# Layer 1's context transposes and key products, moved from the front of the expert part into layer 0's drain

**Profile.** How to read it: one execution, slowest core, us unless ns; L and a number is a source line. 1 busy time by engine, 2 the same in 40 slices (tenths; PEclk the granted TensorE clock), 3 DMA queues, 4 the chain that set the end, 5 groups by cost and what they waited for, 6 DMA issues and landing times.

```text
span 481.9 us, 9589 instructions
## 1 busy us (share of the span) xinstructions
PE 377.4 (78%) x3069; PEld 246.0 (51%) x3069; DVE 358.9 (74%) x1191; ACT 269.2 (56%) x542; POOL 157.9 (33%) x343
## 2 busy tenths in 40 slices
PE   2776999999997468999627789999999843982547
PEld 1543666666654247989602246666665421431147
DVE  7786999999944464574276799999999353798882
ACT  3362777767775146234211267777777822598950
POOL 2552432475441569100173326453433010000000
PEclk9996999999999559999955599999999975996959
DMA  6363444243220022164215012221110000000002
GB/s 198 102 222 108 140 123 117 81 122 110 66 64 7 11 78 60 42 224 160 66 45 142 12 36 80 80 60 52 49 49 4 3 1 1 1 0 0 0 1 87
DMA packets 53381, 33.75 MB, mean 70 GB/s; under 512 B 4924, under 2 KB 50236, under 8 KB 53332
## 3 DMA queue, kind: packets, MB, share of 16 engines
q1 hardware_dynamic: 49132, 29.51, 20.5%
q0 software_dynamic: 1024, 2.10, 1.4%
q10 hardware_dynamic: 3176, 1.54, 1.1%
HBM read 15.86 MB, written 10.09 MB: 54 GB/s over the span
## 4 chain that ended last, share of the span: by engine, by line
PE 57%; DVE 15%; issue 10%; ACT 7%; DMA 4%; POOL 3%; ACTq 2%; SPq 1%; DVEq 0%; POOLq 0%
PE ps L931 11%; PE ps L898 10%; PE ps L918 9%; PE ps L1198 4%; PE ps L1189 4%; DVE mx L820 4%; PE ps L1438 3%; PE ps L1422 3%; DMA qstack<-mt 2%; DVE am L1328 2%; PE ps L970 2%; PE ps L1017 1%; PE ps L956 1%; DVE kstack L1346 1%; PE ps L947 1%
## 5 line engine op out<-in xcount | busy, mean ns | idle before, releaser
L820 DVE TENSOR_REDUCE mx<-ps 128x2 f32<-128x512 f32 x256 | 172.6, 681 | 22.4 <-PE ps L918 22.0
L664 ACT ACTIVATE ex<-ps 128x512 f32<-128x512 f32 x256 | 137.7, 603 | 26.0 <-PE ps L898 24.3
L918 PE MATMUL ps<-kstack,qstack 122*128 122x256 bf16 x512 | 90.3, 293 | 5.7 <-DVE mx L820 4.4
L898 PE MATMUL ps<-qstack,kstack 128*128 128x256 bf16 x512 | 79.8, 277 | 9.4 <-DMA qstack<-mt 6.4
L931 PE MATMUL ps<-ex,vpad 128*32 128x256 f32 x1024 | 68.5, 385 | 0.1
L918 PEld LDWEIGHTS ps<-kstack,qstack 122*128 122x128 bf16 x512 | 46.0, 102 | 30.9 <-DVE mx L820 21.6
L898 PEld LDWEIGHTS ps<-qstack,kstack 128*128 128x128 bf16 x512 | 45.9, 99 | 28.2 <-ACT ex L664 11.5
L931 PEld LDWEIGHTS ps<-ex,vpad 128*32 128x32 f32 x1024 | 26.7, 109 | 24.8 <-issue 10.7
L604 POOL DMA_INDIRECT ctxt<-ys_d,gslot x16 | 15.7, 979 | 49.0 <-DMA ys_d<-on 45.2
L1411 PE MATMUL ps<-c,w3t 128*128 128x512 f32 x48 | 23.6, 648 | 10.3 <-ACT w L1303 10.3
L611 POOL TENSOR_SCALAR xn<-x,nw,nmr 128x128 f32<-128x128 f32 x32 | 14.2, 451 | 50.4 <-DVE nmr L773 43.1
(11 more groups left out here) (202 smaller groups left out, 648.4 us busy)
## 6 DMA issues: line engine op xcount, KB each, us to landing
qstack<-qparts SPq DMA_DIRECT2D x94, 64.0 KB, 2.3
kstack<-kd SPq DMA_DIRECT2D x30, 192.0 KB, 3.0
w<-in_L_ffn_W SPq DMA_DIRECT2D x16, 256.0 KB
kd<-c SPq DMA_DIRECT2D x6, 512.0 KB, 2.8
kd<-c SPq DMA_DIRECT2D x6, 384.0 KB, 3.7
ot<-xs_d SPq DMA_DIRECT2D x23, 64.0 KB, 1.8
ys_d<-on SPq DMA_DIRECT2D x23, 64.0 KB, 1.7
out<-x SPq DMA_DIRECT2D x4, 256.0 KB, 2.2
```

The lines of the kernel that those rows point to most:

```text
L664: C.activation(ex[:, n % 4, r, :, :], st_bank[u % 3][:, :].rearrange("p (k q) -> p k q", k=2), ACT.Exp, scale=ISQ).then_inc(sm("exp_done"), 1)
L820: V.reduce_max(mx[:, n % 2, :, r, p], a_bank[u % 3][:, :].rearrange("q (t k) -> q t k", t=2), AX.X).then_inc(sm("red_done"), 1)
L898: last = T.matmul(st_bank[u % 3][:, S * t:S * t + S], kstack[:, b % RING, r, s, P * t:P * t + P], qstack[:, b % RING, s, :], start=(t == 0 ...
L918: last = T.matmul(a_bank[u % 3][:, S * t:S * t + S], qstack[0:MROW, n % RING, p, P * t:P * t + P], kstack[0:MROW, n % RING, r, p, :], star ...
```

**Starting point.**

| what | before |
|---|---|
| time, median of 3 runs | 482.21 us (482.04 to 483.21) |
| the profiled execution: time, span | 483.92 us, 481.9 us |
| PE, DVE, ACT, POOL busy, share of the span | 78%, 74%, 56%, 33% |
| granted TensorE clock, 150 to 156 us | 1.00 |
| granted TensorE clock, 157 to 180 us | 0.50 in each stretch read |
| granted TensorE clock, 181 to 182 us | 1.00 |
| load of a token tile (ot<-xs_d), issue to landing | 1.8 us median |

**Reference program.**

```python
x = x + attn0(layernorm(x), c, c)          # 16 heads of 8, no K/V projection
x = x + moe(layernorm(x))                  # router, top expert of 8 per token, gelu
# layer 1's attention: keys and values depend on c alone
K = (c @ W_K + b_K).reshape(B, L, H, dk)
V = (c @ W_V + b_V).reshape(B, L, H, dk)
x = x + attn1(layernorm(x) @ W_Q + b_Q, K, V) @ W_O + b_O
x = x + ffn_quantized(layernorm(x))
```

**Change tried.** The transposes move behind the value product of step (8, 1) of layer 0, the four copies of the transposes go into ScalarE's steps (8, 2) and (8, 3), two in each, and one key product with its two copies goes into each of the steps (8, 4) to (8, 7). The wait ahead of the transposes is now for the last reduction of the maxima of scores.

```diff
-        def keys1_pe(pe):
-
-            pe.wait_ge(*upto("exp_done", 0, 16 * B))
+        def turn1_pe(pe):
             for c in range(4):
                 for t in range(4):
                     last = T.transpose(ps[c][:, P * t:P * t + P], ctxt[:, 4 * c + t, :], ident[:, :])
                 last.then_inc(sm("p_ct"), 1)
-            pe.wait_ge(sm("ld_w"), 16 * 9)
-            for c in range(4):
-                pe.wait_ge(sm("a_ct"), c + 1)
-                T.matmul(ps[c][:, :], wk[:, :], ctx_t[:, 512 * c:512 * c + 512], start=True, stop=True).then_inc(sm("p_k", 1), 1)
...
+        def keys1_pe(pe, c):
+            if c == 0:
+                pe.wait_ge(sm("ld_w"), 16 * 9)
+            pe.wait_ge(sm("a_ct"), c + 1)
+            T.matmul(ps[c][:, :], wk[:, :], ctx_t[:, 512 * c:512 * c + 512], start=True, stop=True).then_inc(sm("p_k", 1), 1)
+
+        def turn1_act(act, c):
+            act.wait_ge(sm("p_ct"), c + 1)
+            C.copy(ctx_t[:, 512 * c:512 * c + 512], ps[c][:, :]).then_inc(sm("a_ct"), 1)
+
+        def keys1_act(act, c):
+            if c == 0:
+                act.wait_ge(sm("ld_w"), 16 * 9)
+                act.wait_ge(sm("kd_stored", 0), 16 * SLOTS)
+            act.wait_ge(sm("p_k", 1), c + 1)
+            for dst in (kr[:, 512 * c:512 * c + 512], kp[:, 0, 512 * c:512 * c + 512]):
+                C.activation(dst, ps[c][:, :], ACT.Identity, bias=bqk[:, 1:2]).then_inc(sm("a_k", 1), 1)
...
+                if L == 0 and b == B and s in (2, 3):
+                    turn1_act(act, 2 * s - 4)
+                    turn1_act(act, 2 * s - 3)
+                if L == 0 and b == B and s in (4, 5, 6, 7):
+                    keys1_act(act, s - 4)
...
+                if L == 0 and (b, s) == (B, 1):
+                    pe.wait_ge(*upto("red_done", 0, 16 * B))
+                    turn1_pe(pe)
...
+                if L == 0 and b == B and s in (4, 5, 6, 7):
+                    keys1_pe(pe, s - 4)
...
-            keys1_act(act)
...
-            keys1_pe(pe)
```

**Outcome.** Run time went up by 0.97%.

The changed kernel takes 487.53 us (median of 4 runs, 486.47 to 489.5) against 482.49 us before (4 runs, 482.04 to 483.21): 1.0097 times as long, 95% interval 1.0068 to 1.0126. The profiled execution took 489.5 us, span 487.4 us (before: 483.92 and 481.9).

The account below looks back on a forecast made before the run. The prediction saw no throughput bound at the seam between layer 0's attention and the experts, but a serial chain across TensorE, ScalarE, VectorE and GpSimd. 482.2 - 2.2 + 4.4 + 2.6 = 487.0 us, range 483.7 to 489.5.

Parts of the forecast that it names:

- the 16 transposes lie on the chain for 1.8 us: Drain, before the router product: context transposes add 1.8 us at full clock, half of the 3.67 us at half clock.
- the four copies on none of it: Drain, ScalarE: the four copies of the transposes fit into its waits.
- the next batch's copy on ScalarE moves from 161.52 to between 165.5 and 167: Drain: ScalarE owes eight evictions, 4.8 us, before this copy, with only some 3 us of wait there.
- the drain loses 4.4 us: Drain: the rest moves with the next batch's copy, 3.5 to 5.4 us lost, likeliest 4.4.
- two of the four key products at half clock: Drain, after the output projection: key products, which took 5.5 us from 176.64 before, two of them at half clock.
- 2.2 us won at the first expert product: Front of the experts: the first product can start near 182.2 instead of 184.45.
- one load, one transpose and one copy: Front: first tile's load, issued at 179.77, needs 1.8 us; a transpose and copy then lead to the product near 182.2.
- 2.6 us lost because TensorE, idle for 10 us, starts the experts at half clock: Start of the experts: first 4 to 8 us at half speed cost 2 to 4 us, say 2.6.
- The three terms: Whole kernel: 2.2 us won at the first expert product, 4.4 lost in the drain, 2.6 lost to the clock.

**Why the prediction was right in direction and size, and where its terms missed.**

The main cause of the longer time is that the block (context transposes, key products and their evictions) stands in the drain's serial chain. Run again, the changed kernel took 488.75 us, and 484.58 us on the same chip with the context transposes and key products left out: 4.2 us. In the trace the drain, from the transposes of step (8, 0) to the last product of the router's ranking, goes from 19.23 us to 23.82 and 23.48 in two traces, and to 18.70 with the work left out. The wait at the expert part's front, from which the work came, had hidden it: leaving the work out altogether gave 1.002 of the kernel before (0.9994 to 1.0046), and 1.0015 (0.9991 to 1.004) with 64 unused transposes in the empty wait, which had TensorE's clock at 1.00 at the first expert product.

- Forecast: the 16 transposes lie on the chain for 1.8 us, the four copies on none of it. So it was: 1.90 us on the chain, and ScalarE waited 1.40 us behind the first pair of copies.
- Forecast: the next batch's copy on ScalarE moves from 161.52 to between 165.5 and 167, and the drain loses 4.4 us. It came at 165.56, and the drain lost 4.6 and 4.3 us in two traces. (The range of the copy is 4.0 to 5.5 us behind 161.52, not the 3.5 to 5.4 us that the forecast set beside it.) ScalarE's eight evictions ended last there, and without them TensorE's products would have: with the evictions alone moved to the expert part's front the copy waited for TensorE, and the drain took 21.18 us, against 22.47 in a trace with the evictions in the drain and products of the same 3.60 us. The forecast took two of the four key products at half clock, and that varied: in the trace with the clock at 1.00 through the products the drain lost 3.2 us (22.47), and 4.6 and 4.3 where it fell to 0.50 around them.
- Forecast: 2.2 us won at the first expert product. This term failed. In two traces 1.4 and 1.3 us were won at the first product. The forecast took one load, one transpose and one copy as the way to it. But TensorE's stream has the second tile's transpose ahead of that product, so the second load decides. The chain shows it: that load landed at 186.43, its transpose ran at 186.47, and the product at 186.95. The first tile's transpose had run at 185.47. And even the 1.4 us did not last: from the last product of the ranking to the last expert product the kernel before took 65.08 us, and with the front empty of the block and the clock held at 1.00 by unused transposes it took 64.81 and 65.20 us. Part of this is seen: in the first of these two traces the fourth tile's product, which starts 0.10 us after VectorE's copy of its weights in both kernels, starts 5.52 us behind the first product instead of 4.90, since that copy took 1.68 us instead of 1.02.
- Forecast: 2.6 us lost because TensorE, idle for 10 us, starts the experts at half clock. The state came as forecast, though the idling only kept it: the clock had fallen to 0.50 at about 168 us, in the drain. It stayed there until nearly 192 us, and groups of eight products took 1.71 us instead of 0.89 to 0.95. The Trainium skill, "TensorE: Matmul & The Clock Gate", section "What's actually happening", says that the throttled clock is the default and that activity releases it; the trace agrees, with 0.50 through the wait and 1.00 from 192 us. The size is near, as far as traces tell: the stretch from the first to the last expert product grew by 3.6 and 3.1 us from 51.56. With 64 unused transposes in the wait and the clock at 1.00 it was 52.61 us, 1.05 us above before, which leaves 2.0 to 2.5 us to the clock; the 1.05 us nearly undo what the front had won. In whole-kernel times the term isn't confirmed: with those transposes in the wait the changed kernel stood at 1.0111 in one timing and, on another chip, 1.0054, and without them at 1.0113.
- Forecast: 487.0 us. Measured: 487.53. That the two are so near is partly luck. The three terms were to add up to 4.8 us; in the two traces drain, front and experts add up to 6.8 and 6.0 us. The parts ahead of the change and behind the experts, for which no term stood, were together 1.3 and 1.6 us shorter than in the one trace of the kernel before.

What stays open: what the half clock at the experts' start costs the whole kernel, since executions differ by more than its 2 us, why VectorE's weight copy took longer, and where the remaining 0.4 us of the 1.05 arise.

**What to carry to other kernels.**

An engine's wait in a drain isn't free room when it is a link of a serial chain. Only what fits into that one wait, on each engine in turn, is hidden; here 4.74 us of evictions met 4.42 us of wait, with the products to be done first. Ask of the place a block leaves as well what it costs there. Here the block ran beside the last scatters and the first tiles' loads and put off the first product by only 1.4 us, of which nothing was seen at the last; moved, it left TensorE a wait of 10.64 us and a clock at 0.50. A gain at the start of a pipeline counts only if it is still there at the end, so it is to be followed to the last product. When the start of a pipeline is to be costed, follow the engine's own order up to the operation: here the second tile's transpose, not the first, stood ahead of the first product.

**What the runs showed of the hardware that was not expected.**

The same four key products at the same place in the drain took 4.67 and 5.30 us in two traces of the changed kernel, and 3.60 us with the evictions moved or the front filled. The granted clock differed around them: in the first trace of the changed kernel it was 0.50 from 158 to 161 us and 1.00 from 162, with the evictions moved 1.00 throughout from 155 to 164. The section "What's actually happening" of "TensorE: Matmul & The Clock Gate" in the Trainium skill calls the point of the rise variable from run to run. The traces agree: in the two of the changed kernel, whose first expert products start at 186.74 and 187.02 us, the clock reached 1.00 at about 192 and 190 us. The fall varies as well: behind the same 64 transposes a wait of 1.77 us left the clock at 1.00 in one trace, and one of 1.93 us was followed by products at 0.50 in another.
